# Time mixing of a token model rebuilt: one difference to the running maximum, rectified exponents, sums on TensorE, logarithm and exponential in place of the reciprocal

## The diff under test

The function `time_mix` is rewritten. VectorE now scans `top` straight from PSUM and writes one difference, `gap`, which is the decayed maximum of the past less the new k. ScalarE makes the four exponents of it with Relu (decay, entry, kept past, bonus), four operations into four parts of one tile, and one Exp over all four parts. VectorE multiplies values from PSUM, scans `q` and `p` in rows of two strips' width (the carried column is copied every second strip), and GpSimd makes two products. The two sums, numerator and denominator, are made by TensorE, with the identity as weights, adding in PSUM. In place of the reciprocal ScalarE takes the logarithm and exp of its negative. The loops are written out for all strips, and in one turn VectorE works on strips c, c-1, c-2, c-3 and c-4.

```diff
--- before.py
+++ after.py
@@ -1425,18 +1425,33 @@
             ps = lambda n, s: ctx.enter_context(nc.psum_tensor(f"{name}_{n}", s, F32))
             sem = lambda n: nc.alloc_semaphore(f"{name}_{n}")
             ctile, part = load(ctx, name, RWKV)
-            two = lambda n, w=STRIP: sb(n, [128, 2, w])
...
-                                 "valued", "scanned", "weighted", "summed", "ready", "made", "added", "step"))
+            top, p, q = (sb(n, [128, 2 * STRIP + 1]) for n in ("top", "p", "q"))
+            gap, ev = sb("gap", [128, STRIP]), sb("ev", [128, STRIP])
+            fade = sb("fade", [128, 2, 4, STRIP])
+            er = sb("er", [128, 3, STRIP])
+            past, now_v, under, gated_t, mixed = (sb(n, [128, 2, STRIP]) for n in ("past", "now_v", "under", "gated", "mixed"))
+            w_t, u_t, c_t, n_t = (sb(n, [128, 1]) for n in ("w_t", "u_t", "c_t", "n_t"))
+            KP, RP, DP, OP = (ps(n, [128, 512]) for n in ("KP", "RP", "DP", "OP"))
+            VP, NP = ps("VP", [128, 2, 512]), ps("NP", [128, 2, 512])
+            (loaded, set_up, k_made, v_made, r_made, edged, topped, gapped, relued, exped, er_out, valued, q_scanned,
+             p_scanned, bonus_made, weighted, num_made, den_made, gated, logged, inverted, ready, out_made, added) = (
+                sem(n) for n in ("loaded", "set_up", "k_made", "v_made", "r_made", "edged", "topped", "gapped", "relued",
+                                 "exped", "er_out", "valued", "q_scanned", "p_scanned", "bonus_made", "weighted", "num_made",
+                                 "den_made", "gated", "logged", "inverted", "ready", "out_made", "added"))
             block = ctx.enter_context(nc.Block())
+            DECAY, ENTER, KEEP, BOOST = range(4)
+            def cols(c):
+                return slice(c * STRIP, (c + 1) * STRIP)
+            def before(c):
+                return slice(c % 2 * STRIP, c % 2 * STRIP + STRIP)
+            def behind(c):
+                return slice(c % 2 * STRIP + 1, c % 2 * STRIP + STRIP + 1)
+            def first(c):
+                return slice(c % 2 * STRIP, c % 2 * STRIP + 1)
             @block.sync
             def _(sp):
@@ -1446,149 +1461,180 @@
             def _(pe):
                 pe.wait_ge(loaded, 16)
-                def inward(c, u):
...
-                    outward(CHUNKS - 2 + u, u)
+                def inward(c):
+                    toks = z[:, cols(c)]
+                    if c:
+                        pe.wait_ge(gapped, c)
+                    pe.matmul(KP[:, 0:STRIP], part("wk"), toks, start=True, stop=True).then_inc(k_made, 1)
+                    if c:
+                        pe.wait_ge(er_out, c)
+                    pe.matmul(RP[:, 0:STRIP], part("wr"), toks, start=True, stop=True).then_inc(r_made, 1)
+                    if c >= 2:
+                        pe.wait_ge(bonus_made, c - 1)
+                    pe.matmul(VP[:, c % 2, 0:STRIP], part("wv"), toks, start=True, stop=True).then_inc(v_made, 1)
+                def total(c):
+                    pe.wait_ge(weighted, 2 * c + 2)
+                    pe.wait_ge(bonus_made, c + 1)
+                    if c >= 2:
+                        pe.wait_ge(ready, c - 1)
+                    pe.matmul(NP[:, c % 2, 0:STRIP], base("ident"), past[:, c % 2, :], start=True, stop=False)
+                    pe.matmul(NP[:, c % 2, 0:STRIP], base("ident"), now_v[:, c % 2, :], start=False, stop=True).then_inc(num_made, 1)
+                    if c:
+                        pe.wait_ge(gated, c)
+                    pe.matmul(DP[:, 0:STRIP], base("ident"), under[:, c % 2, :], start=True, stop=False)
+                    pe.matmul(DP[:, 0:STRIP], base("ident"), fade[:, c % 2, BOOST, :], start=False, stop=True).then_inc(den_made, 1)
+                def outward(c):
+                    pe.wait_ge(ready, c + 1)
+                    if c:
+                        pe.wait_ge(added, c)
+                    pe.matmul(OP[:, 0:STRIP], part("wo"), mixed[:, c % 2, :], start=True, stop=True).then_inc(out_made, 1)
+                inward(0)
+                for c in range(CHUNKS + 3):
+                    if c + 1 < CHUNKS:
+                        inward(c + 1)
+                    if 0 <= c - 1 < CHUNKS:
+                        total(c - 1)
+                    if c >= 3:
+                        outward(c - 3)
             @block.scalar
             def _(act):
-                act.preload_act_table(ACT.Exp)
...
-                            act.activation(t[:, u, :], t[:, u, :], ACT.Exp).then_inc(exps, 1)
+                act.preload_act_table_set("natural_log_exp_and_others")
+                act.wait_ge(set_up, 4)
+                def fades(c):
+                    act.wait_ge(gapped, c + 1)
+                    if c >= 2:
+                        act.wait_ge(den_made, c - 1)
+                    act.activation(fade[:, c % 2, DECAY, :], gap[:, :], ACT.Relu, scale=-1.0).then_inc(relued, 1)
+                    act.activation(fade[:, c % 2, ENTER, :], gap[:, :], ACT.Relu).then_inc(relued, 1)
+                    act.activation(fade[:, c % 2, KEEP, :], gap[:, :], ACT.Relu, bias=c_t[:, :], scale=-1.0).then_inc(relued, 1)
+                    act.activation(fade[:, c % 2, BOOST, :], gap[:, :], ACT.Relu, bias=n_t[:, :]).then_inc(relued, 1)
+                    act.wait_ge(relued, 4 * (c + 1))
+                    act.activation(fade[:, c % 2, :, :], fade[:, c % 2, :, :], ACT.Exp, scale=-1.0).then_inc(exped, 1)
+                def receptance(c):
+                    act.wait_ge(r_made, c + 1)
+                    if c >= 3:
+                        act.wait_ge(gated, c - 2)
+                    act.activation(er[:, c % 3, :], RP[:, 0:STRIP], ACT.Exp, scale=-1.0).then_inc(er_out, 1)
+                def inverse(c):
+                    act.wait_ge(gated, c + 1)
+                    act.activation(gated_t[:, c % 2, :], gated_t[:, c % 2, :], ACT.Ln).then_inc(logged, 1)
+                    act.wait_ge(logged, c + 1)
+                    act.activation(gated_t[:, c % 2, :], gated_t[:, c % 2, :], ACT.Exp, scale=-1.0).then_inc(inverted, 1)
+                for c in range(CHUNKS + 2):
+                    if c < CHUNKS:
+                        fades(c)
+                        receptance(c)
+                    if c >= 2:
+                        inverse(c - 2)
             @block.gpsimd
             def _(pool):
-
...
-                        pool.tensor_tensor(m[:, u, :], m[:, u, :], bonus[:, u, :], ALU.add).then_inc(summed, 1)
+                for c in range(CHUNKS):
+                    pool.wait_ge(q_scanned, c + 1)
+                    pool.wait_ge(p_scanned, c + 1)
+                    if c >= 2:
+                        pool.wait_ge(num_made, c - 1)
+                        pool.wait_ge(den_made, c - 1)
+                    pool.tensor_tensor(under[:, c % 2, :], fade[:, c % 2, KEEP, :], q[:, before(c)], ALU.mult).then_inc(weighted, 1)
+                    pool.tensor_tensor(past[:, c % 2, :], fade[:, c % 2, KEEP, :], p[:, before(c)], ALU.mult).then_inc(weighted, 1)
             @block.vector
             def _(dve):
                 dve.wait_ge(loaded, 16)
-                for s, n in ((added, 2), (ready, 2), (summed, 2), (k_out, 4), (v_out, 4), (gaps, 8)):
-                    dve.sem_inc(s, n)
-
                 dve.tensor_scalar(w_t[:, :], part("decay"), 1.0 / TOK, None, ALU.mult).then_inc(set_up, 1)
                 dve.tensor_scalar(u_t[:, :], part("first"), 1.0 / TOK, None, ALU.mult).then_inc(set_up, 1)
                 dve.wait_ge(set_up, 2)
-                FRONT, BACK = 4, 9
...
-                                                   ALU.mult, ALU.add), 1)
+                dve.tensor_tensor(c_t[:, :], w_t[:, :], u_t[:, :], ALU.add).then_inc(set_up, 1)
+                dve.wait_ge(set_up, 3)
+                dve.tensor_scalar(n_t[:, :], c_t[:, :], -1.0, None, ALU.mult).then_inc(set_up, 1)
+                def edge(c, row, value):
+                    if c % STRIPS == 0:
+                        return dve.memset(row[:, 0:1], value)
+                    return dve.tensor_copy(row[:, 0:1], row[:, 2 * STRIP:2 * STRIP + 1])
+                def edges(c, lag):
+                    return 3 * (c // 2) + lag
+                def gaps(c):
+                    if c:
+                        dve.wait_ge(topped, c)
+                    if c % 2 == 0:
+                        edge(c, top, -1e38).then_inc(edged, 1)
+                        dve.wait_ge(edged, edges(c, 1))
+                    dve.wait_ge(k_made, c + 1)
+                    dve.tensor_tensor_scan(top[:, behind(c)], w_t[:, :].broadcast_to([128, STRIP]), KP[:, 0:STRIP],
+                                           top[:, first(c)], ALU.add, ALU.max).then_inc(topped, 1)
+                    dve.wait_ge(topped, c + 1)
+                    if c:
+                        dve.wait_ge(relued, 4 * c)
+                    dve.scalar_tensor_tensor(out=gap[:, :], in0=top[:, before(c)], scalar=w_t[:, :], in1=KP[:, 0:STRIP],
```

(92 more changed lines are left out.)

## What the kernel has to compute

```python
def _wkv(w, u, k, v):
    ...
    def step(carry, kv):
        p, q, o = carry
        kt, vt = kv
        no = jnp.maximum(o, u + kt)
        A = jnp.exp(o - no)
        E = jnp.exp(u + kt - no)
        y = (A * p + E * vt) / (A * q + E)
        no2 = jnp.maximum(w + o, kt)
        A2 = jnp.exp(w + o - no2)
        E2 = jnp.exp(kt - no2)
        return ((A2 * p + E2 * vt, A2 * q + E2, no2), y)
    init = (zeros, zeros, jnp.full((Bb, Cc), -1e+38, k.dtype))
...
h = _ln(x, g1, b1)
k = h @ Wk
v = h @ Wv
sr = jax.nn.sigmoid(h @ Wr)
y = _wkv(spatial_decay / Tlen, spatial_first / Tlen, k, v)
x = x + sr * y @ Wo
```

## The kernel as it stood

| what | before |
|---|---|
| median of 3 runs | 5747.68 us (5747.0 to 5751.72) |
| the profiled execution's own time | 5783.23 us |
| its span | 5781.4 us |
| busy in the span: TensorE, VectorE, ScalarE, GpSimd | 4808.4, 3696.4, 2720.4, 1067.3 us |
| mean granted TensorE clock | 0.932 |

### Profiler output for the unedited kernel

How to read it: one execution, slowest core, us unless ns; L and a number is a source line. 1 busy time by engine, 2 the same in 40 slices (tenths; PEclk the granted TensorE clock), 3 DMA queues, 4 the chain that set the end, 5 groups by cost and what they waited for, 6 DMA issues and landing times. The chain is left out here.

```text
span 5781.4 us, 165787 instructions
## 1 busy us (share of the span) xinstructions
PE 4808.4 (83%) x67264; PEld 2504.2 (43%) x67264; DVE 3696.4 (64%) x6313; ACT 2720.4 (47%) x4340; POOL 1067.3 (18%) x948
## 2 busy tenths in 40 slices
PE   8777778777778799999999999869999995322987
PEld 3566653566653244444444444334444442111333
DVE  7666663666653655555555555357888878898753
ACT  6455566555556333333333333434444465222665
POOL 0444421344431000000000000000000002332630
PEclk9999999999999899999999999979999997665999
DMA  0000000000000000000000000000000000000001
GB/s 15 7 4 4 4 3 2 10 4 5 4 3 2 2 1 1 1 2 1 2 1 1 1 1 2 1 2 15 0 0 0 0 0 2 0 0 0 2 16 44
DMA packets 2861, 24.28 MB, mean 4 GB/s; under 512 B 258, under 2 KB 1282, under 8 KB 1794
## 3 DMA queue, kind: packets, MB, share of 16 engines
q1 hardware_dynamic: 2306, 15.81, 0.7%
HBM read 9.39 MB, written 6.42 MB: 3 GB/s over the span
## 5 line engine op out<-in xcount | busy, mean ns | idle before, releaser
L999 DVE TENSOR_REDUCE att_stat<-att_P 128x1 f32<-128x448 f32 (+1 forms) x1400 | 808.7, 619 | 667.7 <-PE att_P L814 667.5
L920 ACT ACTIVATE att_probs<-att_S 128x896 f32<-128x896 f32 (+1 forms) x700 | 641.6, 917 | 1115.3 <-PE att_S L839 1115.3
L814 PE MATMUL att_P<-Y,att_zr 64*64 64x448 f32 x5488 | 695.8, 544 | 26.4 <-DVE att_stat L999 26.4
L852 PE MATMUL att_U<-att_probs,att_xt 64*64 64x448 f32 x5488 | 706.4, 537 | 0.3 <-ACT att_probs L920 0.3
L839 PE MATMUL att_S<-att_zq,Y 64*64 64x448 f32 x5488 | 691.4, 544 | 10.8 <-ACT att_probs L920 9.9
L493 POOL TENSOR_TENSOR wa_scores<-wa_scores,wa_stat 128x784 f32<-128x784 f32 x256 | 384.4, 1502 | 687.0 <-DVE wa_stat L581 686.9
L577 DVE TENSOR_TENSOR wa_scores<-wa_S,wa_bias 128x784 f32<-128x784 f32 x256 | 248.9, 972 | 385.2 <-PE wa_S L360 385.0
L391 PE MATMUL wa_O<-wa_probsT,wa_vexp 64*64 64x49 f32 x16384 | 341.0, 223 | 113.8 <-issue 113.5
L454 ACT ACTIVATE wa_probsT<-wa_T 128x784 f32<-128x784 f32 x256 | 210.6, 823 | 464.9 <-PE wa_T L373 464.6
L373 PE MATMUL wa_T<-c_base,wa_probs 49*64 49x49 f32 x16384 | 350.4, 222 | 90.2 <-issue 88.5
L1287 PE MATMUL moe_H<-moe_ys,c_moe 64*128 64x392 f32 x2048 | 423.0, 504 | 0.0
(11 more groups left out here) (300 smaller groups left out, 7937.4 us busy)
## 6 DMA issues: line engine op xcount, KB each, us to landing
out<-X SPq DMA_DIRECT2D x1, 6272.0 KB, 16.2
c_rt<-in_routed SPq DMA_DIRECT2D x1, 2290.0 KB
c_moe<-in_moe SPq DMA_DIRECT2D x1, 2060.0 KB
Y<-in_patches SPq DMA_DIRECT2D x1, 1568.0 KB, 6.7
wa_kexp<-in_masks SPq DMA_DIRECT2D x1, 588.0 KB, 4.9
c_wa<-in_swin SPq DMA_DIRECT2D x2, 230.5 KB
c_base<-in_base SPq DMA_DIRECT2D x1, 456.0 KB, 3.1
wa_bias<-in_rpb SPq DMA_DIRECT2D x2, 196.0 KB
```

What stands on the lines that cost most here:

```text
L814: mm = pe.matmul(rate_bank(n, s)[c:c + C], zr[half(s), j % 2, m * 128 + c:m * 128 + c + C], y[half(s), j * TOK + kg * QB:j * TOK + (kg + 1 ...
L852: mm = pe.matmul(U[half(s), c // C, 0:QB], xt[c:c + C, j % 2, kt, half(s)], probs[c:c + C, k % 3, s, :], start=(kt == 0), stop=(kt == KEY_ ...
L920: act.activation(probs[0:w, k % 3, :, :], S[0:w, :, 0:QB], ACT.Exp).then_inc(exped, 1)
L999: dve.tensor_reduce(stat[0:w, i % 2, s, kg:kg + 1], rate_bank(n, s)[0:w], AX, ALU.max).then_inc(maxed, 1)
```

## On the chip

The edit saved 3.4% of the run time.

The changed kernel takes 5554.5 us (5553.3 to 5555.2) against 5748.5 us on the same chip: a ratio of 0.9662, 95% interval 0.9645 to 0.9678, or 194 us less.

The account below looks back on a forecast made before the run. VectorE was taken to bound time mixing before and after: 7.3 us a strip, 234 us, plus 16 to fill and drain, 250 instead of 503; 5747.7 - 253 = 5495, called 5500 us for waits, range 5475 to 5555.

Parts of the forecast that it names:

- VectorE bounds the old stage: Old time mixing: VectorE busy 447 of 503 us, so it sets the pace at 15.7 us a strip.
- 253 us off the stage: Time mixing falls from 503 to 250 us, nearly all on the path, since stages follow one another.
- VectorE bounds the new stage: Changed time mixing: VectorE sets 7.3 us a strip; ScalarE's 5.5 and TensorE's 5.2 us fit under it.
- the clock stays high because TensorE is busy enough: Changed time mixing: with TensorE busy some 70%, clock expected high, eight matmuls taking 5.2 us a strip at 2.4 GHz.
- VectorE's own turn: Changed time mixing, per strip: scans 3.1 plus passes 3.4 us, 7.0 with copies and waits, 7.3 with GpSimd overlap.
- The 0.3 us for GpSimd: Added to VectorE's strip time because GpSimd's two products overlap it, where one pass took 1.12 us.
- The forecast of 250 us: Changed time mixing stage: 234 us for all strips at 7.3 us each, plus about 16 us.
- The 16 us for filling and draining: Changed time mixing: about 16 us to fill and drain five strips, added to 234 us.
- The worst case named: Time mixing at 1.2 GHz with a serial engine chain, about 5765 us; chance of slower 0.02.
- about 5600 us if the low clock bound TensorE: Changed time mixing: only TensorE at the low clock bounds it, 10.4 us a strip; no separate chance given.
- a chain of all engines of over 16 us a strip: Five-strip ring becomes serial through TensorE, GpSimd, VectorE, ScalarE at 1.2 GHz: about 5765 us; chance of slower 0.02.

## Looking back

### Why the prediction was right in its direction and too low in its time

**The main cause of the 194 us.** The old time mixing was paced by VectorE, which was busy for 447 of 503 us. The change took 252 us of work off it, and since the stages follow one another, what the stage lost the kernel lost: the stage went from 503 to 314 us. That VectorE's passes were on the path is shown by the old kernel without its reciprocal, which lost 83 us, 32 times 2.60. The other passes that went (three differences, the maximum, the denominator's product and sum) were not tried one by one; their share is argued from their durations in the trace of the old kernel, where the denominator's product and sum alone were 79 us of VectorE's time (columns: busy us, mean ns of one, idle before):

```profile
L1563 DVE TENSOR_TENSOR mix_a<-mix_a,mix_e 128x392 f32<-128x392 f32 x32 | 40.6, 1268 | 1.1
L1562 DVE TENSOR_TENSOR mix_a<-mix_a,mix_q 128x392 f32<-128x392 f32 x32 | 38.3, 1197 | 0.0
```

**Right: VectorE bounds the old stage, and the kernel gets much faster.** The forecast was 5500 us in a range of 5475 to 5555; 5554.5 lies at its very end. It forecast 253 us off the stage, and 189 came off. The missing 64 us are three errors, of which one went the other way; with that one sized right the forecast would have been some 49 us lower, so it is luck that the time lies in the range.

**Wrong: VectorE bounds the new stage.** The prediction gave VectorE 7.3 us a strip and took it for the new pace. It was not: VectorE idled 119 of 314 us, waiting for TensorE's denominator for 94 of them. The failed step is the one that held each engine's work in a turn, the time from one strip to the next, against VectorE's (5.5 us ScalarE, 5.2 us TensorE, both under 7.3) and never followed the waits around. ScalarE starts a strip's exponents only when the sums of the strip two back are made, because the buffer of exponents has two slots. Those sums stand in TensorE's queue behind the matmul for r, which waits until ScalarE has emptied r of the strip before, and ScalarE does that after the same strip's exponents. That loop costs 8.27 us whatever VectorE does. With three slots for the exponents the kernel took 0.947 of the old time instead of 0.966 (110 us less), and with exp(-r) moved ahead of the exponents 0.948. With the reciprocal put back on VectorE, in place of ScalarE's logarithm and exponential, it lost about 16 us, where 32 passes of 2.60 us would be 83.

**Wrong: the clock stays high because TensorE is busy enough.** The prediction read 0.95 from the layernorm ahead, with TensorE busy 89% of the time, and expected the clock to stay high at 70%. Measured: busy 71% (223.7 of 313.8 us), clock 0.85. Here TensorE's pause is one piece, 2.7 us a turn, behind which the first matmuls start 1.26 to 1.31 us apart, the 1.2 GHz level, and then 0.66, the 2.4 GHz level. The long turns of 9.8 and 10.1 us, 23 of the last 29, are these. With three matmuls a strip put into the pause, whose results are overwritten, the clock was 0.98, the turns 8.1 to 8.5 us, and the kernel 34 us faster. That run made the pause shorter and TensorE busier (89%) at once, so which of the two held the clock up is open. The Trainium skill, page "TensorE: Matmul & The Clock Gate", section "A second HAM failure mode: psum-queue depth-cycling", describes a kernel in which short idle times between groups of matmuls make the clock swing between its two levels; the traces here agree, with 0.85 for pauses of 2.7 us and 0.98 where they shrank to 0.7.

**Wrong, in the other direction: VectorE's own turn.** 6.5 us for nine passes, 0.5 for copies and waits and 0.3 for GpSimd made 7.3. With the ring cut by the third slot, it was 5.82 to 6.12 us. The pass of 0.57 us was read as a duration, but neighbours start 0.45 to 0.48 us apart: the nine durations of a turn without copies add up to 6.47 us, and the turn took 5.82. Copies and waits took some 0.1 us a strip and not 0.5. The 0.3 us for GpSimd were not there: VectorE's gate, product and addition took 0.56 us each while GpSimd ran over them. In the old kernel the same pass took 0.62 us alone and 1.12 under a GpSimd product (start, duration, engine):

```profile
5116.92 0.62 DVE L1537 SCALAR_TENSOR_TENSOR mix_a<-mix_top,mix_w_t 128x392 f32<-128x392 f32 x1
...
5120.21 1.53 POOL L1506 TENSOR_TENSOR mix_ev<-mix_e,mix_v 128x392 f32<-128x392 f32 x1 [11.51 <-ACT mix_e L1495]
...
5121.05 1.12 DVE L1537 SCALAR_TENSOR_TENSOR mix_a<-mix_top,mix_w_t 128x392 f32<-128x392 f32 x1
```

The Trainium skill, page "SBUF — State Buffer", section "SBUF: two separate sides", says that VectorE and GpSimd block one another over a port pair when VectorE's instruction has two inputs in SBUF and GpSimd's reads SBUF. The traces agree: the stretched pass read two, and those that kept 0.56 us read one from PSUM. No run changed that alone.

**The sum, as measured.** The stage is 201.4 us when VectorE paces it (three slots for the exponents), 274.9 us with the ring but at the high clock (the matmuls in the pause), and 313.8 us as changed. So the ring costs 73.5 us and the clock behind its pause 38.9 us. The forecast of 250 us missed both, 112 us, and had VectorE and the filling 49 us too high, so its stage came out 64 us too short. The 16 us for filling and draining were about right: 201.4 less 32 turns of 5.92 us is 12 us.

**The worst case named was real in part.** The prediction gave about 5600 us if the low clock bound TensorE. The clock did sink, but only for the first matmuls behind most pauses. It also named a chain of all engines of over 16 us a strip, tied to the low clock. A loop of waits did set the pace, but it is 8.27 us long and stands at the high clock as well.

### What to carry to other kernels

When a pipeline is made deeper, add up each engine's work, and then each loop of waits: start at one instruction, follow who releases it, through the order of the queues as well, until the same instruction of a later strip comes, and divide by the strips between. A wait that seems to have slack (two slots, one matmul ahead in the queue) can close such a loop; swapping two calls may open it for nothing. And a pause of TensorE that comes every turn can cost twice, once as a pause and once as a low clock after it: here 73.5 and 38.9 us of the stage.

### What was not expected of the hardware

- With a pause of 2.7 us in each turn of 8 to 10 us, and TensorE busy 71%, the granted clock was 0.85; 35% more matmuls, put into the same pause, made it 0.98 and the kernel 34 us faster.
- VectorE passes of 392 columns whose duration is 0.56 us start 0.45 to 0.48 us apart when nothing is waited for, so six of them, three scans and the copies take 5.8 to 6.1 us, under the 6.5 us that their durations add up to.
- GpSimd products do not lengthen VectorE passes that read one operand from PSUM (0.56 us under two products of 1.02 us), and themselves take 1.02 us, where the three multiplies of the old kernel averaged 1.50, 1.48 and 1.11.
